# A four-layer graph network on one core: RMS weight applied at the PSUM eviction, one SiLU activation per pair

**Profile.** How to read it: one execution, slowest core, us unless ns; L and a number is a source line. 1 busy time by engine, 2 the same in 40 slices (tenths; PEclk the granted TensorE clock), 3 DMA queues, 4 the chain that set the end, 5 groups by cost and what they waited for, 6 DMA issues and landing times.

```text
span 2400.0 us, 43192 instructions
## 1 busy us (share of the span) xinstructions
PE 2260.7 (94%) x14084; PEld 2021.2 (84%) x14084; DVE 1708.6 (71%) x3673; ACT 1385.3 (58%) x3378; POOL 1054.3 (44%) x1368
## 2 busy tenths in 40 slices
PE   4719999999999999999999999999999999999997
PEld 3517798898989889898989889898988989898986
DVE  3425868777786868778686868778686877868654
ACT  1223656666565656656565656656564666656455
POOL 2013544444445445444544445444444544453442
PEclk9859999999999999999999999999999999999998
DMA  5332424233242424334242423324242433424000
GB/s 149 76 101 74 95 58 98 70 74 86 70 91 63 95 62 84 81 70 90 59 94 65 95 69 75 83 74 92 59 95 61 85 83 68 92 63 88 14 10 18
DMA packets 621924, 181.77 MB, mean 76 GB/s; under 512 B 548287, under 2 KB 587175, under 8 KB 621703
## 3 DMA queue, kind: packets, MB, share of 16 engines
q1 hardware_dynamic: 620551, 177.90, 32.9%
q0 software_dynamic: 480, 1.07, 0.2%
q10 hardware_dynamic: 672, 0.05, 0.0%
HBM read 161.50 MB, written 17.43 MB: 75 GB/s over the span
## 4 chain that ended last, share of the span: by engine, by line
PE 88%; DVE 4%; issue 3%; DMA 2%; ACT 2%; POOL 1%; SPq 0%; DVEq 0%; ACTq 0%; POOLq 0%
PE ps L975 28%; PE ps L977 27%; PE ps L976 27%; DMA plain<-in_adj 1%; PE ps L1036 1%; DVE y L826 1%; PE ps L962 1%; PE ps L1089 1%; PE ps L1081 1%; PE ps L953 1%; DVE blocks L780 1%; DVE h_lo L832 1%; DMA v_x<-in_x 1%; DVE sq_sum L894 1%; POOL sq_sum L507 0%
## 5 line engine op out<-in xcount | busy, mean ns | idle before, releaser
L975 PE MATMUL ps<-adj_hi,h_hi 128*128 128x512 f32 x1536 | 617.8, 402 | 68.7 <-DVE h_lo L832 68.4
L977 PE MATMUL ps<-adj_hi,h_lo 128*128 128x512 f32 x1536 | 608.2, 396 | 0.0
L976 PE MATMUL ps<-adj_lo,h_hi 128*128 128x512 f32 x1536 | 607.3, 395 | 0.0
L507 POOL TENSOR_TENSOR sq_sum<-sq_sum,sq 128x256 f32<-128x256 f32 x384 | 325.5, 848 | 246.3 <-ACT sq L641 230.4
L975 PEld LDWEIGHTS ps<-adj_hi,h_hi 128*128 128x128 f32 x1536 | 291.0, 189 | 120.6 <-issue 53.1
L977 PEld LDWEIGHTS ps<-adj_hi,h_lo 128*128 128x128 f32 x1536 | 288.9, 188 | 68.2
L976 PEld LDWEIGHTS ps<-adj_lo,h_hi 128*128 128x128 f32 x1536 | 291.3, 190 | 46.8
L975 PE MATMUL ps<-ac_hi,w_hi 128*128 128x256 f32 x1024 | 292.0, 285 | 6.2 <-ACT hid L630 3.5
L975 PE MATMUL ps<-w_hi,act_hi 128*128 128x256 f32 x1024 | 293.9, 287 | 2.1 <-DVE act_lo L906 2.1
L977 PE MATMUL ps<-w_hi,act_lo 128*128 128x256 f32 x1024 | 290.9, 284 | 0.0
L976 PE MATMUL ps<-w_lo,act_hi 128*128 128x256 f32 x1024 | 290.7, 284 | 0.0
(11 more groups left out here) (131 smaller groups left out, 5162.3 us busy)
## 6 DMA issues: line engine op xcount, KB each, us to landing
blocks<-in_adj SPq DMA_DIRECT2D x1024, 64.0 KB, 2.3
plain<-in_adj SPq DMA_DIRECT2D x256, 256.0 KB, 2.7
out_x<-tail SPq DMA_DIRECT2D x64, 256.0 KB, 2.3
x_rows<-in_x SPq DMA_DIRECT2D x16, 512.0 KB, 3.8
x_rows<-in_x SPq DMA_DIRECT2D x16, 384.0 KB
v_w<-in_L_gnn_W SPq DMA_DIRECT2D x10, 512.0 KB, 5.4
x_rows<-in_x SPq DMA_DIRECT2D x16, 103.0 KB
stage<-in_L_gnn_W SPq DMA_DIRECT2D x1, 1024.0 KB, 7.5
```

Of the source, the lines that this page charges most:

```text
L507: nc.gpsimd.tensor_tensor(sq_sum[:, :], sq_sum[:, :], sq[:, q, :], ALU.add).then_inc(sum_ok, 1)
L975: nc.tensor.matmul(o, w_hi, m_hi, start=start, stop=False, skip_group_check=skip)
L976: nc.tensor.matmul(o, w_hi, m_lo, start=False, stop=False, skip_group_check=skip)
L977: return nc.tensor.matmul(o, w_lo, m_hi, start=False, stop=stop, skip_group_check=skip)
```

**Old kernel.**

| | before |
|---|---|
| median of 3 runs | 2402.57 us (2401.95 to 2404.59) |
| profiled execution, time / span | 2401.84 us / 2400.0 us |
| TensorE (PE) busy | 2260.7 us, 94% of the span |
| TensorE weight load (PEld) busy | 2021.2 us, 84% |
| VectorE (DVE) busy | 1708.6 us, 71% |
| ScalarE (ACT) busy | 1385.3 us, 58% |
| GpSimd (POOL) busy | 1054.3 us, 44% |
| mean granted TensorE clock | 0.981 of full speed |

**Task.**

```python
h = relu(layernorm(x));  x = x + L0(h, adj)          # grouped 25-node GCN, nodes 0 to 24 only
h = relu(layernorm(x));  x = x + adj @ (h @ weight) + bias
h = relu(layernorm(x));  x = x + relu(concat(h, (adj/rowsum) @ h) @ weight + bias)
h = relu(layernorm(x))   # layer 3, D = 256, H = 1024
agg = epsilon * h + einsum('bnm,bmd->bnd', adjacency, h)
h = einsum('bnd,dh->bnh', agg, W1) + b1
var = mean(square(h), axis=-1)
h = silu(h * rsqrt(var + 1e-6) * rms_weight)
x = x + einsum('bnh,hd->bnd', h, W2) + b2
```

**Patch.** The bias eviction of the up projection now also multiplies by the RMS weight, with a bias that is the product of bias and weight: `hid = w * psum + (w * b1)`. That product, `b1w_col`, is a 128x8 tile made once by VectorE in the opening. The squares are still taken from PSUM with the plain bias. SiLU, which had the weight as its scale column and ran once for each 128x256 tile, has no column operand now and runs once over the pair, 128x512. The order tables and the semaphores' counts are as they were.

```diff
--- before.py
+++ after.py
@@ -64,7 +64,7 @@
         ident = sb("ident", [P, P])
         ones = sb("ones", [P, 1])
         bias1, bias2, bias3 = (sb(n, [P, D]) for n in ("bias1", "bias2", "bias3"))
-        b1_col, rmsw_col = sb("b1_col", [P, NH]), sb("rmsw_col", [P, NH])
+        b1_col, rmsw_col, b1w_col = sb("b1_col", [P, NH]), sb("rmsw_col", [P, NH]), sb("b1w_col", [P, NH])
         minus_half = sb("minus_half", [P, 8])
         epsilon_col = sb("epsilon_col", [P, 1])
 
@@ -627,7 +627,8 @@
                     src = bank(HID[p % 2]).rearrange("p (a b) -> p a b", b=CH)
                     for q in range(2):
                         k = 2 * p + q
-                        last = nc.scalar.activation(hid[:, k, :], src[:, q, :], ACT.Identity, bias=b1_col[:, k:k + 1])
+                        last = nc.scalar.activation(hid[:, k, :], src[:, q, :], ACT.Identity, bias=b1w_col[:, k:k + 1],
+                                                    scale=rmsw_col[:, k:k + 1])
                     last.then_inc(hid_ok, 1)
                 elif kind == "sq":
                     _, c, p = step
@@ -649,10 +650,8 @@
                     _, c, p = step
                     n = PAIRS * c + p
                     act.wait_ge(scaled_ok, upto(g, PAIRS * NC, n + 1))
-                    for q in range(2):
-                        k = 2 * p + q
-                        last = nc.scalar.activation(hid[:, k, :], hid[:, k, :], ACT.Silu, scale=rmsw_col[:, k:k + 1])
-                    last.then_inc(silu_ok, 1)
+                    pair = hid[:, 2 * p:2 * p + 2, :]
+                    nc.scalar.activation(pair, pair, ACT.Silu).then_inc(silu_ok, 1)
                 elif kind == "act_hi":
                     _, c, p = step
                     n = PAIRS * c + p
@@ -718,6 +717,7 @@
                     nc.vector.tensor_tensor(agf, agf, dg[:, 3, :].unsqueeze(2).broadcast_to([r, ng * tiles, r]), ALU.mult).then_inc(v_ag_ok, 1)
 
                 dve.wait_ge(vectors_in, 16 * 9)
+                link(nc.vector.tensor_tensor(b1w_col[:, :], b1_col[:, :], rmsw_col[:, :], ALU.mult))
                 link(nc.vector.reduce_max(v_red[:, 0:1], v_fw[:, 0, :], axis=AX.X))
                 nc.vector.tensor_scalar(v_red[:, 1:2], v_red[:, 0:1], -1.0, None, ALU.mult).then_inc(v_fw_sub, 1)
                 dve.wait_ge(v_fw_exp, 1)
```

**Effect.** New time over old: 0.9953, so close to no change.

| | before | after |
|---|---|---|
| median, side by side | 2403.05 us (2401.37 to 2406.13, 6 runs) | 2391.92 us (2391.18 to 2393.09, 6 runs) |
| ratio | | 0.9953, 95% interval 0.994 to 0.9966 |
| profiled execution, time / span | 2401.84 / 2400.0 us | 2391.18 / 2389.4 us |

What follows compares the result with a forecast made beforehand. TensorE was taken to bound the kernel almost throughout. A net drain gain of 0.8 to 1.7 us plus 1 to 3 us from steady idle and drain clock made about 3.3 us less: 2399.2 us, range 2394 to 2403.5.

Steps and rivals of the forecast that it cites:

- no measurable difference as the likeliest case: Whole kernel: time within 0.2% of before, given a chance of 0.64, against 0.31 for faster and 0.05 for slower.
- the forecast sum: Whole kernel: net drain gain of 0.8 to 1.7 us plus 1 to 3 us from steady idle and drain clock, about 3.3 us less.
- TensorE bounds the kernel, and only its idle time of 12.3 us in 1800 can be won: Steady stretch: PE is busy 1787.67 of 1800 us at full clock, so other engines could win only 12.3 us.
- The pair of SiLU saves 386 ns and 99 us in all, off the path: ScalarE: one 626 ns SiLU replaces two totalling 1012 ns, saving about 386 ns per pair, 99 us over 256 pairs.
- The second column operand of the bias eviction costs 0 to 98 ns: ScalarE's 512 hid activations: a second column adds between nothing and about 98 ns each, 0 to 50 us in all.
- ScalarE loses 49 to 99 us, nearly all off the path: ScalarE, whole kernel: busy time falls by 49 to 99 us of 1385, nearly all of it off the path.
- The drain gains 0.8 to 1.7 us, and its clock may rise a little: Drain: SiLU's 4.4 us shrinks by 1.7, hid's 4.2 grows by 0 to 0.9; the clock may rise a little.
- closing steady idle: Steady stretch: earlier ScalarE may close part of 12.3 us idle; with a higher drain clock, 1 to 3 us more.
- The other side, TensorE waiting for a later hid: Each of 16 graphs: hid 0.2 us later per pair, TensorE waits once or twice, about 2408 us; slower had 0.05.

**Why the prediction was wrong.**

The forecast was 2399.2 us, 2394 to 2403.5, with no measurable difference as the likeliest case; the kernel took 2391.92 us against 2403.05. The main cause of the measured gain is where the tiles lie in SBUF, the on-chip memory. The change allocates one new tile of 32 bytes per partition ahead of the adjacency tiles and the other matmul operands that are made in the kernel, and all of these start 32 bytes further on, while the weights stay. With that, a matmul of 256 columns starts on average 117.5 to 119.1 ns after the one before it instead of 120.1 to 120.5, and a steady graph takes 136.13 instead of 136.87 us. The kernel before with nothing but an unused tile of that size at that place took 2394.11 us, ratio 0.9959 (0.9943 to 0.9974), and 136.13 us per graph; the full change with the column allocated last took 2402.46 us, ratio 0.9996 (0.9984 to 1.0008), and 136.88 us per graph. The change as made has 0.9953 (0.994 to 0.9966). That the forecast sum and the result are both on the faster side is luck: the forecast came to it by another way, and without the move of the tiles nothing of the gain is left that can be measured.

- **TensorE bounds the kernel, and only its idle time of 12.3 us in 1800 can be won.** The first half held, and no other engine won any of that idle time; the second half is the step that failed. It took PE's busy time for fixed work, to which the change could do nothing. Busy time of PE is made of overlapping matmuls (one of 256 columns is busy 0.28 us, and the next starts 0.12 us after it), and their spacing can change with no change in busy share: in the same 1366 steady microseconds PE was busy 1356.5 us before and 1356.4 after, at a clock of 1.00, but did 8630 matmuls before and 8672 after. The forecast had no term for this; it is worth 14 x 0.74 = 10.4 us of the 10.7 by which the profiled executions differ.
- **The pair of SiLU saves 386 ns and 99 us in all, off the path.** One of 632 ns for two of 506 saves 380 ns by the means, but only 69.7 us of busy time, because activations overlap and the mean times the count overstates them. The Trainium skill (ScalarE: Activation LUTs, section What ACT_TABLE_LOAD costs) has back-to-back activations overlap by about 93 ns; the 512 SiLU activations of before, 259 us by mean times count, were busy 228.8 us, which goes in that direction.
- **The second column operand of the bias eviction costs 0 to 98 ns.** It cost 92 (471 to 563 ns), near the top of the range. The same section of the Trainium skill gives about 93 ns for each pointer operand, and the trace agrees.
- **ScalarE loses 49 to 99 us, nearly all off the path.** It lost 24.5 us, a size that was off, and off the path it was: with the tiles in their old places the whole change made no measurable difference, and PE's waits for VectorE's h_lo in ten steady graphs stayed at 9.5 and 9.6 us. The 1 to 3 us that were expected from closing steady idle did not come.
- **The drain gains 0.8 to 1.7 us, and its clock may rise a little.** ScalarE's relief gave none of it that shows. TensorE's waits from 2150 us to the end are 16.9 us in all before and 16.6 in the whole change with its tile last, where the places are the same; they are 17.9 with the unused tile and 18.2 in the changed kernel, again with the same places. From the last graph's first aggregation matmul to the last matmul it took 203.4 us before and 201.4 after, but 201.8 with the unused tile alone and 204.8 with the change and its tile last. These go with the time at the half clock in it, 20.1, 12.6, 16.1 and 23.1 us; what sets that time was not tried.
- **The other side, TensorE waiting for a later hid.** It did not come: in ten steady graphs PE has no wait for the hid eviction in either trace. In the drain these waits are 5.1 us before and 6.5 after, but 6.0 with the unused tile alone and 5.1 with the change and its tile last, so the second column is not what made them longer.

So the mechanism that was argued, relief of ScalarE, is real on ScalarE and next to nothing of the time: by the interval of the run with the tile last it is worth between 3.8 us less and 1.9 us more. It is not other engines or transfers getting in TensorE's way either: spacings of the weights matmuls of layers 1 and 2 with no ScalarE, VectorE or GpSimd instruction and no DMA packet under way have a mean of 120.0 ns before and 118.5 after. What about the places makes the rate stays open. It is tied in the main to a matmul's own operands: with 64 bytes put only before act_hi and act_lo, the down projection's spacing fell by 4.1 to 4.7 ns, the up projection's stayed within 0.2, and the kernel took 2391.55 us, ratio 0.9949. It is no simple rule of alignment: shifts of all later tiles by 32, 64 and 128 bytes gave 136.13, 135.40 and 136.47 us per graph against 136.87 with none, and the long aggregation matmuls went the other way (235.3 to 236.0 ns with 32 bytes, though 234.1 when the adjacency tiles stayed in place). With act alone moved, two of their three groups rose by 0.7 and 0.8 ns though their own operands had stayed. Whether single addresses or pairs of them make a matmul slow was not tried.

**What to carry to other kernels.**

Where tiles are allocated one behind the other, as here, a change that adds, removes or resizes one moves those behind it. In a kernel bound by back-to-back matmuls that alone may be worth more than the change: between 0.3% and 1.0% here, for an unused tile. Before a gain is credited to the arithmetic, run the old kernel with an unused tile of that size in that place, or allocate the new tile last. And read TensorE by matmuls per fixed stretch or by their spacing, not by its busy share, which in the steady stretch did not move at all.

**What the hardware showed unexpectedly.**

- At the full clock the mean spacing of one and the same group of 256-column float32r matmuls (w2 high against act low) was 119.8 ns in the kernel before and 115.1 ns with act moved by 64 bytes; order, shapes and the rest of the program were the same. The Trainium skill (TensorE: Matmul & The Clock Gate, section Back-to-back issue gap) says that in a stream of weight loads and matmuls both set the spacing, and has 262 cycles for an isolated matmul of 256 columns, 109 ns as an estimate at 2.4 GHz; this group is above that by 6 to 11 ns, depending on the place.
- The best of the kernels run, 2378.54 us, is the old one with an unused tile of 64 bytes: 0.9896 (0.9874 to 0.9917). All five shifts that were run, with steady periods of 135.40 to 136.47 us, are faster than the layout of before with 136.87.
- A stretch of 3.4 us at the half clock level, beginning between 230 and 239 us, is in the profiles of the changed kernel, of the change with its tile last and of the 32-byte (both places) and 64-byte shifts, where the first graph's period is 108.1 to 108.9 us; the kernel before and the two others (128 bytes, 64 before act_hi) have none, and 106.8 to 107.0 us. What starts it is not known from these runs.
